# The sort stage of a graph network: 16-bit offsets in SBUF, a halved reduction and wider relus on ScalarE

## The chip, the core and the metric

The kernel runs on one core of one Trainium2 chip. The metric is device time in microseconds (us): the median of three runs of the whole kernel. The engines are named as the profile names them: PE is TensorE's matmul side, PEld its weight load, DVE is VectorE, ACT is ScalarE, POOL is GpSimd and SP is SyncE.

## The reference, cut to what matters

A graph of 12,500 nodes with 64 features and 412,500 edges goes through two message-passing layers, each behind a layer norm. Both layers sum a value of each edge into the node named by `src`:

```python
e_rowsum = jax.ops.segment_sum(edge_e, edge[0], num_segments=N)[:, None]
h_prime = jax.ops.segment_sum(edge_e[:, None] * h_e[edge[1]], edge[0], num_segments=N)
...
aggr = jax.ops.segment_sum(msg, src, num_segments=N)
```

The kernel does these sums chunk by chunk of 128 nodes. To that end it first sorts the edges by chunk (`src` divided by 128: 98 real chunks and one for padding), writing a record of 8 words per edge (position in the chunk, the other node's chunk and position, four attributes) into its sorted place in `rec_d`. The sort is the stage that the change touches; all later stages read its records.

## The kernel before

**Tiling of the sort.** The edges lie as 128 partitions by 3224 columns. A supertile is 26 columns (`J`), 3328 edges; there are 124 supertiles (`NS`), and the loops on all engines run over them, two at a time with two sets of buffers (`b` is 0 or 1). `NC` is 99 chunks.

**One supertile on DVE** (function `supertile`, lines 646 to 695, all in one order written by hand, most instructions waiting for the one before through `need`):

- Lines 649 to 652 take the counts of the supertile's edges per chunk from PSUM (`RT`, written by PE) and scan them into start offsets `INC`.
- Line 653 adds to `INC` the counts of edges in earlier partitions: `A2`, two groups of 99 offsets, 32-bit floats in PSUM.
- Line 658 signals `l_rdy`, on which POOL waits before it spreads the *previous* supertile.
- Line 659 multiplies the flags `B` (a one-hot over chunks for each of 26 columns: 26 by 99 in bf16, in SBUF) with `A2` into `prod` (32-bit floats in SBUF). Line 663 sums `prod` over the 99 chunks, so each edge has its offset in `sel`.
- Line 664 adds `wp` (rank among equal neighbours), lines 665 to 672 split the result in segment and lane and signal `seg_rdy`, on which ACT waits.
- Line 674 makes the lane one-hot `OHL`; `flags` (line 614) compares for the next supertile's `B`; line 681 makes 10 of the 26 segment one-hots of 512 columns in `DH` and signals `d_rdy`.
- `before` (lines 622 to 628) computes the next `wp`; lines 686 to 692 compute destinations; `take_out` (lines 636 to 640) copies the previous supertile's placed records out of PSUM.

**ACT** (`segments`, lines 776 to 789) makes the other 16 one-hots (`ACTD`), each as Square of (segment minus column), line 781, and then as Relu of (1 minus that), line 787, 16 instructions of 512 columns each, and signals `da_rdy`.

**POOL** (`spread`, `scatter`): waits for `l_rdy`, multiplies the record's pieces by the lane one-hot (line 830, 624 elements a partition; line 832, 2496 elements; both read two tensors in SBUF), signals `e_rdy`, then issues four indirect DMAs (line 844) that write the supertile before that to `rec_d`, then splits the next attributes in three bf16 pieces (lines 813 to 822).

**PE** (`ranks`, `place`): `place` waits for `e_rdy`, `d_rdy` and `da_rdy`, runs 4 groups of 27 matmuls (lines 747 and 749), then `ranks` runs 78 matmuls on `B` (lines 731 to 737) for the supertile two further, and signals `rt_rdy`, on which line 649 waits.

Of the kernel before, what the change touches and what calls it, by code (L numbers as in the profile page):

```python
# [8 lines left out]
BF16 = mybir.dt.bfloat16  # L9
I32 = mybir.dt.int32  # L10
U16 = mybir.dt.uint16
ALU = mybir.AluOpType
ACT = mybir.ActivationFunctionType
AX = mybir.AxisListType.X
# [35 lines left out]
def build(nc, x, src, dst, attr, w0t, wm1, bm1, gm1, betm1, wm2, bm2, gm2, betm2,  # L50
# [14 lines left out]
    with ctx:  # L65
# [41 lines left out]
        def take(words, dt=F32):  # L107
            a = big[:, top[0]:top[0] + words]
            top[0] += words
            assert top[0] <= BIG, top[0]  # L110
            return a if dt == F32 else a.bitcast(dt)
# [290 lines left out]
        late_at = top[0]  # L402
        EX = [take(J * CH * L // 2, BF16) for _ in range(2)]
        EX4 = [e.rearrange("p (j c l) -> p j c l", c=CH, l=L) for e in EX]
        JNC = J * NC // 2
        B = [HA[:, 3 * COLS + b * JNC:3 * COLS + (b + 1) * JNC].bitcast(BF16) for b in range(2)]
        assert 3 * COLS + 2 * JNC <= NC * (D + AGW)
        B3 = [x.rearrange("p (j c) -> p j c", c=NC) for x in B]
        prod = take(J * NC)
        late_end = top[0]  # L410
        attb = [take(J * 4) for _ in range(2)]
        rem = take(J * 4)
# [9 lines left out]
        stage = [take(NW * L * REC) for _ in range(2)]  # L422
        stage4 = [z.rearrange("p (w l c) -> p w l c", l=L, c=REC) for z in stage]
        ix = [take(NW, I32) for _ in range(2)]
        ACTD = 16
        iota_w = take(WS // 2, BF16)
        crow = take(NW * CH * L // 2, BF16)
        crow4 = crow.rearrange("p (w c l) -> p w c l", c=CH, l=L)
# [38 lines left out]
        RT = [ps[:, b * 512:b * 512 + 384] for b in range(2)]  # L467
        Y = [ps[:, 1024 + b * 512:1024 + b * 512 + NW * CH * L] for b in range(2)]
        Y4 = [y.rearrange("p (w c l) -> p w c l", c=CH, l=L) for y in Y]
        A2 = ps[:, 2048:2048 + 2 * NC].rearrange("p (g c) -> p g c", g=2)  # L470
        l_f = ps[:, 2560:2560 + J]
        zps = ps[:, 2560 + J:2561 + J].to_broadcast([P, NC])

# [13 lines left out]
        with nc.Block() as block:  # L487
# [37 lines left out]
            def _(v):  # L525
# [50 lines left out]
                for c, value in enumerate((-1.0, float(N // P * P), float(N % P))):  # L576
                    v.memset(crow4[0:1, :, c, :], value)
                v.memset(ANC[:, 0:1], 0.0)
                v.memset(ps[:, 2560 + J:2561 + J], 0.0)
                v.memset(ANC[:, NC + 1:NC + 2], float(DUMP + MID))  # L580
                link(v.memset(INC[:, 0:1], float(-MID)))
# [22 lines left out]
                def need(n):  # L604
                    v.wait_ge(s_c, n)
# [5 lines left out]

                def flags(b, s):

                    n = go(v.tensor_tensor(B3[b], iota_b[:, 0:NC].unsqueeze(1).to_broadcast([P, J, NC]),
                                           S[:, ds(s * J, J)].unsqueeze(2).to_broadcast([P, J, NC]), ALU.is_equal))
                    need(n)
                    v.sem_inc(b_rdy, 1)

# [27 lines left out]
                def supertile(b, s, first=False, last=False):  # L646
                    consume(v, rt_rdy)
                    n_all = RT[b][:, 256:256 + NC]
                    need(go(v.tensor_scalar(n_i, n_all, float(L - 1), None, ALU.add)))
                    need(go(v.tensor_scalar(n_i, n_i, 3, 3, ALU.logical_shift_right, ALU.logical_shift_left)))  # L650
                    need(go(v.tensor_copy(n8, n_i)))
                    need(go(v.tensor_tensor_scan(INC[:, 1:NC + 1], n8, zps, float(-MID), ALU.add, ALU.add)))
                    a2 = go(v.tensor_tensor(A2, INC[:, 0:NC].unsqueeze(1).to_broadcast([P, 2, NC]),
                                            RT[b][:, 0:256].rearrange("p (g c) -> p g c", g=2)[:, :, 0:NC], ALU.add))
                    go(v.tensor_tensor(gpos[1 - b], gpos[b], n_all, ALU.add))
                    need(a2)
                    if not first:
                        v.sem_inc(l_rdy, 1)
                    n = go(v.tensor_tensor(prod.rearrange("p (g j c) -> p g j c", g=2, j=GJ),
                                           B[b].rearrange("p (g j c) -> p g j c", g=2, j=GJ),  # L660
                                           A2.unsqueeze(2).to_broadcast([P, 2, GJ, NC]), ALU.mult))
                    need(n)
                    need(go(v.tensor_reduce(sel, prod.rearrange("p (j c) -> p j c", c=NC), AX, ALU.add)))
                    need(go(v.tensor_tensor(q_i, sel, wp[b], ALU.add)))
                    sg = go(v.tensor_scalar(sg_i, q_i, 3, None, ALU.arith_shift_right))
                    li = go(v.tensor_scalar(l_i, q_i, L - 1, None, ALU.bitwise_and))
                    need(sg)
                    seg = go(v.tensor_copy(seg_f[b], sg_i))
                    need(li)
                    lf = go(v.tensor_copy(l_f, l_i))  # L670
                    need(seg)
                    v.sem_inc(seg_rdy, 1)
                    need(lf)
                    need(go(v.tensor_tensor(OHL[b], iota_b[:, 0:L].unsqueeze(1).to_broadcast([P, J, L]),
                                            l_f.unsqueeze(2).to_broadcast([P, J, L]), ALU.is_equal)))
                    if not last:
                        flags(1 - b, s + 1)
                    if first:
                        v.wait_ge(s_cast, 5)
                    for j in range(J - ACTD):  # L680
                        n = go(v.tensor_scalar(DH[b][:, j * WS:(j + 1) * WS], iota_w, seg_f[b][:, j:j + 1], None, ALU.is_equal))
                    need(n)
                    v.sem_inc(d_rdy, 1)
                    if not last:
                        before(1 - b, s + 1)
                    need(go(v.tensor_tensor(ANC[:, 1:NC + 1], gpos[b], INC[:, 0:NC], ALU.subtract)))
                    need(go(v.tensor_tensor(STEP, ANC[:, 1:NC + 2], ANC[:, 0:NC + 1], ALU.subtract)))
                    for w in range(NW):
                        n = go(v.scalar_tensor_tensor(out=hit3[:, w, :], in0=INC, scalar=g8[:, w:w + 1], in1=STEP,
                                                      op0=ALU.is_le, op1=ALU.mult, accum_out=dsum[:, w:w + 1]))  # L690
                    need(n)
                    go(v.tensor_tensor(dest[b], dsum, g8, ALU.add))
                    if not first:
                        take_out(1 - b)
                    settle()
# [17 lines left out]
            def _(t):  # L713
# [14 lines left out]
                def ranks(b):  # L728
                    consume(t, b_rdy)
                    for j in range(GJ):  # L730
                        t.matmul(RT[b][:, 0:NC], tri_b, B3[b][:, j, :], start=(j == 0), stop=(j == GJ - 1))
                    for j in range(GJ, J):
                        t.matmul(RT[b][:, 128:128 + NC], tri_b, B3[b][:, j, :], start=(j == GJ), stop=False)
                    for j in range(GJ):
                        t.matmul(RT[b][:, 128:128 + NC], ones_b, B3[b][:, j, :], start=False, stop=(j == GJ - 1))
                    for j in range(J):
                        m = t.matmul(RT[b][:, 256:256 + NC], ones_b, B3[b][:, j, :], start=(j == 0), stop=(j == J - 1))
                    m.then_inc(rt_rdy, 1)

                def place(b):  # L740
# [21 lines left out]
            @block.scalar  # L762
            def _(a):
                a.wait_ge(s_v, 1)
                a.activation(Hd, I0, ACT.Copy).then_inc(s_cast, 1)
                a.wait_ge(s_v, 4)
                a.activation(S, I0, ACT.Copy).then_inc(s_cast, 1)
                a.wait_ge(s_hist, 1)
                a.wait_ge(s_v, 8)
                a.activation(PC[:, :, 0], I0, ACT.Copy, bias=1.0).then_inc(s_cast, 1)  # L770
                a.activation(PC[:, :, 1], I1, ACT.Copy, scale=-1.0).then_inc(s_cast, 1)
                a.activation(PC[:, :, 2], s_i, ACT.Copy, scale=-1.0).then_inc(s_cast, 1)

                a.wait_ge(s_cast, 5)

                def segments(b):
                    consume(a, seg_rdy)
                    consume(a, da_free[b])
                    for n in range(ACTD):
                        j = J - ACTD + n  # L780
                        a.activation(DH[b][:, j * WS:(j + 1) * WS], iota_w, ACT.Square, scale=-1.0,  # L781
                                     bias=seg_f[b][:, j:j + 1]).then_inc(s_sq, 1)
                    for n in range(ACTD):
                        j = J - ACTD + n
                        a.wait_ge(s_sq, n + 1)
                        o = DH[b][:, j * WS:(j + 1) * WS]
                        last = a.activation(o, o, ACT.Relu, scale=-1.0, bias=1.0)  # L787
                    last.then_inc(da_rdy, 1)
                    a.sem_inc(s_sq, -ACTD)
                with a.Fori(0, NS // 2) as i:  # L790
                    for b in range(2):
                        segments(b)
# [1476 lines left out]
```

## Time and profile before

| what | value |
|---|---|
| median of three runs | 14630.19 us (14626.67 to 14637.61) |
| the profiled execution, span from its first to its last instruction | 14632.4 us |
| DVE busy over the whole span | 8187.7 us (56%) |
| POOL busy | 9920.3 us (68%) |
| PE busy | 6029.0 us (41%) |
| ACT busy | 4342.3 us (30%) |

The profile shows nothing outside that span: its own time is the span, 14632.4 us, which lies within the three runs. The shares are means over stages with quite different limits; the sort is the stretch from about 322 to 2855 us, and what bounds it is read from its own rows. In the timeline rows below the columns are start, duration (us), engine, line, operation, output and inputs, count, and in brackets the engine's idle time before it with what ended it; when several instructions of a line follow each other they are merged into one row, its duration running from the first start to the last end.

### The profile page before, as it was taken

To read this page: it belongs to the slowest core of one execution; us is meant where nothing else is said; L and a number is where in the kernel's file an instruction comes from. 1 tells how busy PE (TensorE), PEld (TensorE's weight loads), DVE (VectorE), ACT (ScalarE), POOL (GpSimd) and SP (SyncE) were. 2 spreads that over 40 slices of the span, in tenths; PEclk is the share of its full clock that TensorE was granted. 3 is DMA by queue.
4 is the path that set the end of the run, shared out by engine and by line. 5 is a ranking of instruction groups with operands and counts; after the bars stand their busy time and mean duration, and the time that the engine had idled before them with its cause. 6 is when DMAs were issued, how large, how long until landed. Compare 5 with 4: busy or idle time off the path is not lost. (4 is left out here: it accounts for less than half of the span.)

```text
span 14632.4 us, 190137 instructions
## 1 busy us (share of the span) xinstructions
PE 6029.0 (41%) x50077; PEld 4977.9 (34%) x50078; DVE 8187.7 (56%) x17597; ACT 4342.3 (30%) x8364; POOL 9920.3 (68%) x10588
## 2 busy tenths in 40 slices
PE   3555555411111111111179633333333333288998
PEld 3555545411111111111078522222222222136997
DVE  6999999733343334343288844444444444367776
ACT  1888888700000000000079500000000000054334
POOL 0666666677777777777567467777777777604774
PEclk6777777755555555555589866666666666699999
DMA  2000000133333333333634332333333333574332
GB/s 67 9 9 9 9 9 9 26 88 88 88 87 88 88 88 87 88 87 88 66 124 152 93 80 81 81 81 81 81 81 81 81 82 83 67 239 139 106 106 78
DMA packets 1142542, 1160.65 MB, mean 79 GB/s; under 512 B 688977, under 2 KB 832977, under 8 KB 1142226
## 3 DMA queue, kind: packets, MB, share of 16 engines
q1 hardware_dynamic: 845842, 680.39, 16.6%
q0 software_dynamic: 235008, 248.13, 10.8%
q10 hardware_dynamic: 61632, 231.44, 4.0%
q8 instruction: 24, 0.39, 0.0%
q14 instruction: 36, 0.29, 0.0%
HBM read 872.56 MB, written 286.75 MB: 79 GB/s over the span
## 5 line engine op out<-in xcount | busy, mean ns | idle before, releaser
L1606 POOL DMA_INDIRECT big<-b_d,big x3424 | 3279.4, 958 | 1238.8 <-issue 980.1
L1092 POOL DMA_INDIRECT big<-h_d,big x3424 | 3308.5, 966 | 1061.7 <-issue 989.6
L1146 PE MATMUL ps<-big 128*128 x3424 | 653.2, 371 | 3788.7 <-PEq L147 3784.8
L1146 PEld LDWEIGHTS ps<-big 128*128 128x128 bf16 x3424 | 500.7, 164 | 3940.9 <-issue 3940.9
L1680 PE MATMUL ps<-big 128*128 x3424 | 565.6, 316 | 2902.3 <-PEq L147 2902.2
L1177 DVE TENSOR_TENSOR HA<-big 128x1024 f32<-128x1024 f32 x214 | 262.2, 1225 | 2528.0 <-DVEq L147 2526.6
L1680 PEld LDWEIGHTS ps<-big 128*128 128x128 bf16 x3424 | 409.3, 156 | 3219.4 <-issue 3219.3
L1929 POOL TENSOR_SCALAR big<-iota_f,big 128x128 f32<-128x128 f32 x1498 | 877.7, 609 | 847.6 <-DMA big<-rec_d 534.3
L1719 DVE TENSOR_TENSOR big<-ps,big 128x1024 f32<-128x1024 f32 x214 | 262.0, 1224 | 2024.2 <-DVEq L147 2024.2
L781 ACT ACTIVATE big<-big 128x512 bf16<-128x512 bf16 x1984 | 1228.9, 708 | 280.4 <-ACTq L147 280.4
L1100 ACT ACTIVATE big<-big 128x16 int32<-128x16 f32 x214 | 49.3, 230 | 4237.4 <-ACTq L147 4237.4
L787 ACT ACTIVATE big<-big 128x512 bf16<-128x512 bf16 x1984 | 1042.2, 614 | 0.0
L844 POOL DMA_INDIRECT rec_d<-big x496 | 839.2, 1692 | 282.1 <-POOLq L147 154.0
L1615 ACT ACTIVATE big<-big 128x16 int32<-128x16 f32 x214 | 49.1, 229 | 3123.1 <-ACTq L147 3123.1
L749 PE MATMUL ps<-big 128*128 128x120 bf16 x12896 | 956.1, 249 | 0.0
L749 PEld LDWEIGHTS ps<-big 128*128 128x128 bf16 x12896 | 932.3, 117 | 0.0
L1312 POOL TENSOR_SCALAR big<-iota_f,big 128x128 f32<-128x128 f32 x856 | 687.6, 818 | 331.6 <-DMA big<-rec_d 294.5
L1387 PE MATMUL ps<-big 128*128 128x128 f32 x6848 | 815.9, 277 | 101.7 <-DVE big L1312 89.0
L1387 PEld LDWEIGHTS ps<-big 128*128 128x128 f32 x6848 | 782.7, 192 | 134.7 <-issue 132.7
L1723 DVE TENSOR_REDUCE ps<-ps 128x256 f32<-128x768 f32 x856 | 820.5, 959 | 0.0
L2005 PE MATMUL ps<-big 128*128 128x64 f32 x6848 | 788.4, 273 | 2.0 <-DVE big L1929 1.9
L2005 PEld LDWEIGHTS ps<-big 128*128 128x128 f32 x6848 | 781.9, 192 | 2.2 <-issue 2.2
(405 smaller groups left out, 14622.3 us busy)
## 6 DMA issues: line engine op xcount, KB each, us to landing
big<-e_d SPq DMA_DIRECT2D x428, 512.0 KB, 3.2
rows_d<-big ACTq DMA_DIRECT2D x214, 544.0 KB, 2.8
big<-rows_d SPq DMA_DIRECT2D x214, 544.0 KB, 3.3
HA<-slots_d SPq DMA_DIRECT2D x214, 512.0 KB, 3.7
big<-slots_d SPq DMA_DIRECT2D x214, 512.0 KB, 4.5
e_d<-big ACTq DMA_DIRECT2D x214, 512.0 KB
big<-rec_d SPq DMA_DIRECT2D x860, 64.0 KB, 3.0
big<-h_d,big POOLq DMA_INDIRECT x3424
```

Source lines behind the costliest of these rows:

```text
L749: m = t.matmul(o, DH[b][:, j * WS + w * P:j * WS + (w + 1) * P], EX[b][:, j * CH * L:(j + 1) * CH * L], start=False, stop=(j == J - 1))
L781: a.activation(DH[b][:, j * WS:(j + 1) * WS], iota_w, ACT.Square, scale=-1.0, bias=seg_f[b][:, j:j + 1]).then_inc(s_sq, 1)
L787: last = a.activation(o, o, ACT.Relu, scale=-1.0, bias=1.0)
L844: gp.indirect_dma_start(rec_d, bass.IndirectOffsetOnAxis(ix[b][:, w:w + 1], 0), stage[b][:, w * L * REC:(w + 1) * L * REC], None).then_inc ...
L1092: gp.indirect_dma_start(G[g][:, t * ROW:(t + 1) * ROW], None, h0_d, bass.IndirectOffsetOnAxis(idx[g][:, t:t + 1], 0)).then_inc(gath[g], 16)
L1146: m = t.matmul(XS[h][:, n, 0:3 * D + 3], OT3[g % 2][:, o, :], T0[:, ds(chunks[o // 2] * TW, 3 * D + 3)], start=True, stop=True)
L1387: m = t.matmul(ps[:, o:o + P], O4[g][:, n * P:(n + 1) * P], G0[g][:, n * ROW:n * ROW + P], start=(n % 2 == 0), stop=(n % 2 == 1))
L1606: gp.indirect_dma_start(G[g][:, t * D:(t + 1) * D], None, b_d, bass.IndirectOffsetOnAxis(idx[g % 2][:, t:t + 1], 0)).then_inc(gath[g], 16)
L1680: m = t.matmul(XST[q % 2][:, n // 2, n % 2, :], OT3[g % 2][:, o, :], T1[:, ds(chunks[o // 2] * (3 * D), 3 * D)], start=True, stop=True)
L1723: v.tensor_reduce(x, XSQ[q % 2], AX, ALU.add).then_inc(s_e, 1)
L1929: last = eng.tensor_scalar(u1.O[b][:, n * P:(n + 1) * P], iota_f[:, :], u1.rec[b][:, n * REC:n * REC + 1], None, ALU.is_equal)
L2005: m = t.matmul(ps[:, o:o + D], u1.O[b][:, n * P:(n + 1) * P], MSG[b][:, n * D:(n + 1) * D], start=(n % 2 == 0), stop=(n % 2 == 1))
```

## The change

Four things change in the sort stage.

- Flags and `prod` get rows of 100 (`NCP`) in place of 99; the matmuls still read 99 of them.
- `A2` moves from PSUM, 32-bit floats, to SBUF, 16-bit integers (`A2f`, cleared once ahead of the loop). `prod` becomes 16-bit integers. The product on line 659 therefore reads two tensors in SBUF, all operands 2 bytes wide.
- The sum over 99 chunks becomes an addition of the second 50 columns of each row to the first 50, in place, and a sum over 50.
- ACT makes 17 one-hots instead of 16, DVE 9 instead of 10; ACT's 16 Relus of 512 columns become two, over 9 and 8 segments (4608 and 4096 columns).

```diff
+        NCP = NC + 1
+        assert NCP % 4 == 0
+        JNC = J * NCP // 2
...
-        prod = take(J * NC)
+        prod = take(J * NCP // 2, I16)
+        prod3 = prod.rearrange("p (j c) -> p j c", c=NCP)
...
-        ACTD = 16
+        ACTD = 17
+        HALF = (ACTD + 1) // 2
...
-        A2 = ps[:, 2048:2048 + 2 * NC].rearrange("p (g c) -> p g c", g=2)
+        A2f = take(NCP, I16)
+        A2 = A2f.rearrange("p (g c) -> p g c", g=2)
...
-                    n = go(v.tensor_tensor(B3[b], iota_b[:, 0:NC].unsqueeze(1).to_broadcast([P, J, NC]),
-                                           S[:, ds(s * J, J)].unsqueeze(2).to_broadcast([P, J, NC]), ALU.is_equal))
+                    n = go(v.tensor_tensor(B3[b], iota_b[:, 0:NCP].unsqueeze(1).to_broadcast([P, J, NCP]),
+                                           S[:, ds(s * J, J)].unsqueeze(2).to_broadcast([P, J, NCP]), ALU.is_equal))
...
-                    a2 = go(v.tensor_tensor(A2, INC[:, 0:NC].unsqueeze(1).to_broadcast([P, 2, NC]),
+                    a2 = go(v.tensor_tensor(A2[:, :, 0:NC], INC[:, 0:NC].unsqueeze(1).to_broadcast([P, 2, NC]),
...
-                                           A2.unsqueeze(2).to_broadcast([P, 2, GJ, NC]), ALU.mult))
+                                           A2.unsqueeze(2).to_broadcast([P, 2, GJ, NCP]), ALU.mult))
                     need(n)
-                    need(go(v.tensor_reduce(sel, prod.rearrange("p (j c) -> p j c", c=NC), AX, ALU.add)))
+                    need(go(v.tensor_tensor(prod3[:, :, 0:NCP // 2], prod3[:, :, 0:NCP // 2],
+                                            prod3[:, :, NCP // 2:NCP], ALU.add)))
+                    need(go(v.tensor_reduce(sel, prod3[:, :, 0:NCP // 2], AX, ALU.add)))
...
-                    for n in range(ACTD):
-                        j = J - ACTD + n
-                        a.wait_ge(s_sq, n + 1)
-                        o = DH[b][:, j * WS:(j + 1) * WS]
+                    for n, m in ((0, HALF), (HALF, ACTD)):
+                        a.wait_ge(s_sq, m)
+                        o = DH[b][:, (J - ACTD + n) * WS:(J - ACTD + m) * WS]
                         last = a.activation(o, o, ACT.Relu, scale=-1.0, bias=1.0)
```

## Rows read from the trace of the kernel before

**Rows 1.** Stretches, 322 to 2855 us: each engine's busy time, granted clock, DMA
```profile
core 0: us, PE busy (x) PEld busy (x) DVE busy (x) ACT busy (x) POOL busy (x), PEclk, DMA share, GB/s
322.00:2855.00 2533.00, 1328.76 (x21279) 1313.37 (x21279) 2304.26 (x5324) 2253.72 (x3958) 1734.96 (x1354) 0.75 0.03 9
```

**Rows 2.** One line's instructions, line 649: duration min/median/max, first and last start
```profile
L649 DVE TENSOR_SCALAR big<-ps x124: 260/260/263, 322.0 to 2834.1; 128x99 int32<-128x99 f32 x124
```

**Rows 3.** Timeline of DVE, one supertile in the middle of the sort
```profile
2016.52 0.26 DVE L649 TENSOR_SCALAR big<-ps 128x99 int32<-128x99 f32 x1 [0.46 <-DVEq L147]
...
2018.22 2.83 DVE L659 TENSOR_TENSOR big<-HA,ps 128x2574 f32<-128x2574 bf16 x1
2021.09 2.83 DVE L663 TENSOR_REDUCE big<-big 128x26 f32<-128x2574 f32 x1
2023.96 0.20 DVE L664 TENSOR_TENSOR big<-big 128x26 int32<-128x26 f32 x1
...
2025.28 2.84 DVE L614 TENSOR_TENSOR HA<-iota_b,HA 128x2574 bf16<-128x2574 bf16 x1 [0.17 <-DVE big L674]
2028.27 3.38 DVE L681 TENSOR_SCALAR big<-big 128x512 bf16<-128x512 bf16 x10
...
2037.14 0.26 DVE L649 TENSOR_SCALAR big<-ps 128x99 int32<-128x99 f32 x1 [0.79 <-DVEq L147]
```

**Rows 4.** Timeline of POOL, the same supertile
```profile
2018.52 1.24 POOL L830 TENSOR_TENSOR big<-HA,big 128x624 bf16<-128x624 bf16 x1 [3.57 <-POOLq L147]
2019.71 4.40 POOL L832 TENSOR_TENSOR big<-big 128x2496 bf16<-128x2496 bf16 x1
2025.35 3.67 POOL L844 DMA_INDIRECT rec_d<-big  x1 [1.23 <-POOLq L147]
2029.33 0.96 POOL L844 DMA_INDIRECT rec_d<-big  x1 [0.30 <-issue]
```

**Rows 5.** Timeline of DVE, the first two supertiles
```profile
329.67 0.19 DVE L664 TENSOR_TENSOR big<-big 128x26 int32<-128x26 f32 x1
...
333.83 2.72 DVE L681 TENSOR_SCALAR big<-big 128x512 bf16<-128x512 bf16 x10
...
347.58 0.46 DVE L664 TENSOR_TENSOR big<-big 128x26 int32<-128x26 f32 x1
...
349.01 2.84 DVE L614 TENSOR_TENSOR HA<-iota_b,HA 128x2574 bf16<-128x2574 bf16 x1
```

**Rows 6.** Timeline of POOL, the first two supertiles
```profile
321.94 0.27 POOL L818 CAST big<-big 128x104 bf16<-128x104 f32 x1 [0.17 <-POOL big L815]
...
343.59 4.40 POOL L832 TENSOR_TENSOR big<-big 128x2496 bf16<-128x2496 bf16 x1
...
349.23 2.76 POOL L818 CAST big<-big 128x104 bf16<-128x104 f32 x1 [0.17 <-POOL big L815]
```

**Rows 7.** Groups by line and shape, DVE, 322 to 2855 us: busy us, mean ns
```profile
L663 DVE TENSOR_REDUCE big<-big 128x26 f32<-128x2574 f32 x124 | 351.3, 2833 | 4.3
...
L628 DVE TENSOR_REDUCE big<-big 128x26 f32<-128x338 bf16 x123 | 62.2, 506 | 4.3
L622 DVE TENSOR_TENSOR big<-HA 128x338 bf16 x120 | 61.3, 511 | 18.0 <-DVE big L681 9.0
...
L626 DVE TENSOR_TENSOR big<-big 128x338 bf16<-128x338 bf16 x123 | 41.3, 336 | 4.3
```

**Rows 8.** Timeline of PE, the same supertile as rows 3
```profile
2024.69 0.26 PE L747 MATMUL ps<-big 128*128 128x120 bf16 x1 [10.04 <-PEq L147]
...
2033.68 1.37 PE L737 MATMUL ps<-HA,big 128*128 128x99 bf16 x26
```

**Rows 9.** Timeline of ACT over two supertiles
```profile
2014.38 8.40 ACT L787 ACTIVATE big<-big 128x512 bf16<-128x512 bf16 x16
2024.86 9.91 ACT L781 ACTIVATE big<-big 128x512 bf16<-128x512 bf16 x16 [2.08 <-ACTq L147]
```

**Rows 10.** Groups by line and shape, ACT, the whole span: busy us, mean ns
```profile
L787 ACT ACTIVATE big<-big 128x512 bf16<-128x512 bf16 x1984 | 1042.2, 614 | 0.0
...
L1970 ACT ACTIVATE big<-big 128x1024 f32<-128x1024 f32 x214 | 222.7, 1041 | 7.6 <-DVE big L2034 7.6
```

More of the change, by code:

```diff
@@ L11 @@
 U16 = mybir.dt.uint16
+I16 = mybir.dt.int16
 ALU = mybir.AluOpType
@@ L404, in build @@
         EX4 = [e.rearrange("p (j c l) -> p j c l", c=CH, l=L) for e in EX]
-        JNC = J * NC // 2
+        NCP = NC + 1
+        assert NCP % 4 == 0
+        JNC = J * NCP // 2
         B = [HA[:, 3 * COLS + b * JNC:3 * COLS + (b + 1) * JNC].bitcast(BF16) for b in range(2)]
         assert 3 * COLS + 2 * JNC <= NC * (D + AGW)
-        B3 = [x.rearrange("p (j c) -> p j c", c=NC) for x in B]
-        prod = take(J * NC)
+        B3 = [x.rearrange("p (j c) -> p j c", c=NCP) for x in B]
+        prod = take(J * NCP // 2, I16)
+        prod3 = prod.rearrange("p (j c) -> p j c", c=NCP)
+        take(J * NC - J * NCP // 2)
         late_end = top[0]
@@ L578, in _ @@
                 v.memset(ANC[:, 0:1], 0.0)
+                v.memset(A2f, 0.0)
                 v.memset(ps[:, 2560 + J:2561 + J], 0.0)
@@ L730, in ranks @@
                     for j in range(GJ):
-                        t.matmul(RT[b][:, 0:NC], tri_b, B3[b][:, j, :], start=(j == 0), stop=(j == GJ - 1))
+                        t.matmul(RT[b][:, 0:NC], tri_b, B3[b][:, j, 0:NC], start=(j == 0), stop=(j == GJ - 1))
                     for j in range(GJ, J):
-                        t.matmul(RT[b][:, 128:128 + NC], tri_b, B3[b][:, j, :], start=(j == GJ), stop=False)
+                        t.matmul(RT[b][:, 128:128 + NC], tri_b, B3[b][:, j, 0:NC], start=(j == GJ), stop=False)
                     for j in range(GJ):
-                        t.matmul(RT[b][:, 128:128 + NC], ones_b, B3[b][:, j, :], start=False, stop=(j == GJ - 1))
+                        t.matmul(RT[b][:, 128:128 + NC], ones_b, B3[b][:, j, 0:NC], start=False, stop=(j == GJ - 1))
                     for j in range(J):
-                        m = t.matmul(RT[b][:, 256:256 + NC], ones_b, B3[b][:, j, :], start=(j == 0), stop=(j == J - 1))
+                        m = t.matmul(RT[b][:, 256:256 + NC], ones_b, B3[b][:, j, 0:NC], start=(j == 0), stop=(j == J - 1))
                     m.then_inc(rt_rdy, 1)
```

## The prediction, on record before the changed kernel ran

> **What bounds the kernel now.** I read the busy times of the sort's stretch first: of 2533 us DVE is busy 2304 and ACT 2254, so either could set the pace, while PE and POOL have much air [rows 1]. Then one line's instructions: line 649 opens a supertile, 124 of them start between 322.0 and 2834.1 us, so a supertile takes 2512.1 / 123 = 20.42 us [rows 2]. Then the timeline of one supertile. On DVE one instruction follows the other with gaps of hundredths, and the longest pause, 0.46 or 0.79 us, is in front of line 649 [rows 3]. It is not PE that is late there: PE's last matmul for that line ends at 2033.68 + 1.37 = 2035.05, and line 649 starts at 2037.14 [rows 8]. ACT pauses 2.08 us before each supertile's first Square [rows 9], POOL 3.57 us before line 830 [rows 4]. So DVE's own list of instructions is the bound, and a microsecond taken from it is worth 123 us, until the next loop binds. That loop runs from line 649 over POOL and PE back to line 649: 2.00 us to line 830's start, 5.59 until line 832 ends at 2024.11, 0.58 to the first matmul, 10.36 to PE's end [rows 3, 4, 8]: 18.53 us and a signal, say 18.75.
>
> The second thing to see is who holds up whom. Line 830 starts 0.3 us behind line 659 and runs through lines 659 and 663 at an even 1.24 and 4.40 us [rows 3, 4]. Those two DVE instructions read one SBUF tensor each, the product's other operand being in PSUM. It is otherwise where a DVE instruction reads two SBUF tensors:
>
> - Line 664 takes 0.19 us with POOL idle. In the second supertile it starts at 347.58 while POOL is still in line 832, and takes 0.46: it ends at 348.04, and line 832 ends at 347.99 [rows 5, 6]. It waited for the POOL instruction's end and finished 0.05 us behind it. In the usual supertile it also ends 0.05 behind line 832 (2024.16 and 2024.11) [rows 3, 4].
> - The other way round, POOL's line 818 takes 0.27 us alone, but 2.76 when line 614 (two SBUF tensors) started 0.22 us ahead of it: it ends at 351.99, line 614 at 351.85 [rows 5, 6]. The first of each supertile's indirect DMAs likewise takes 3.67 us instead of 0.96, started 0.07 us behind line 614 and ended 0.90 behind its end [rows 3, 4].
>
> So a DVE instruction with two SBUF tensors and a POOL instruction that reads SBUF take turns, and whichever comes second waits for the whole of the other.
>
> **The change part by part.** Times below are counted from the start of line 659, per supertile.
>
> *The product.* Its length goes from 2574 to 2600. The nearest row is line 626, a 16-bit product whose second operand is repeated as `A2` is: 338 elements in 0.336 us, where line 622 with the same count takes 0.511 and the reduction of line 628 0.506 [rows 7]. From lines 663 and 628, (2833 - 506) / (2574 - 338) = 1.04 ns an element is the full-price slope; line 626 pays half of it (338 x 0.52 = 0.176, and 0.160 fixed). I take 0.160 + 2600 x 0.52 = 1.51 us, from 2.83; the other bound, if integers mixed with bf16 don't pair, is 2.83 x 2600 / 2574 = 2.86. No row has a 16-bit integer. The Trainium skill (Vector Engine (DVE) Microarchitecture Reference, section 5.1) asks for two-byte operands with a step of one, and not for one type; by it the product takes the lower bound, as line 626 suggests.
>
> *The halving and the reduction.* 1300 elements each: the addition 0.160 + 0.68 = 0.84 (bound 1.51), the reduction 0.15 + 1.35 = 1.51, with 0.035 between, as between lines 659 and 663 [rows 3]; 2.39 in place of 2.83. Alone, with POOL idle, product to line 664 would thus shrink by 1.32 + 0.44 = 1.76 us.
>
> *But product and halving now both read two SBUF tensors*, and POOL's lines 830 and 832 start 0.3 us behind the product by the signal of line 658, which the change leaves in place. Taking turns:
>
> 1. The product holds POOL off until 1.51. Line 830 then runs; a POOL instruction that waited ended 0.90 behind DVE's end for a length of 0.96, and 0.14 for 0.27, so some 0.1 of its start is already done: 1.51 + 1.24 - 0.1 = 2.65.
> 2. The halving, issued at 1.55, waits for line 830, and ends at 2.65 + 0.05 + the rest of its stream, (650 - 26) x 1.04 ns = 0.65: 3.35.
> 3. Line 832, issued meanwhile, waits for the halving: 3.35 + 4.40 - 0.1 = 7.65. The reduction reads one tensor and runs beside it, done at 4.9.
> 4. Line 664 (two SBUF tensors) is issued at 4.9 and waits for line 832: 7.65 + 0.05 = 7.70.
>
> Today line 664 ends at 2024.16 - 2018.22 = 5.94 [rows 3]. So this stretch grows by 1.76 us. The order in step 2 is a choice: between lines 830 and 832 the halving has been waiting, and I let the one that waited go first; no row shows such a hand-over. The Trainium skill (SBUF — State Buffer, "Who interferes with whom") says the same of order, that who issues first holds the port for the whole instruction; by it the halving goes ahead of line 832 and the sum is this one.
>
> *One DVE one-hot less*: ten of line 681 take 3.38 us beside the indirect DMAs and 2.72 with POOL idle [rows 3, 5]. The DMAs' share stays, so one is worth 2.72 / 10 = 0.27 (bounds 0.27 and 0.34). *Flags*: 26 elements more, +0.03. *`A2` written to SBUF* (line 653), the one clearing of `A2f` and the matmuls' wider row pitch: 99 columns are read as before, and line 653 ends ahead of the signal as before; 0, bounds of -0.1 and +0.1.
>
> *ACT*: 17 Squares, 9.91 x 17 / 16 = 10.53; a Relu costs 0.614 for 512 columns and 1.041 for 1024 [rows 10], 0.83 ns a column, so 4.03 and 3.60, 7.63 against 8.40 [rows 9]. ACT goes from 18.31 to 18.16 us, beneath the supertile's length in every case here; it costs and gives nothing, and would bind only under 18.2.
>
> *What is late next*: with POOL's end at 7.65, PE's loop is 1.70 + 7.65 + 0.58 + 10.36 + 0.2 = 20.5, still shorter than DVE's 20.42 + 1.76 - 0.27 + 0.03 = 21.94. Flags and indirect DMAs both shift with line 832 and meet as they do now.
>
> *Sum*: +1.52 us for each of the 123 supertiles behind whose signal POOL spreads (the first gives none): +187. Against the profiled execution's 14632.4 that is 14819, and the runs' median lies 2 us lower: 14817.
>
> **The rivals.**
>
> - *The halving waits for line 832 too* (POOL's two instructions follow each other within 0.04 us, and nothing gets between): line 832 ends at 2.65 + 4.36 = 7.01, halving 7.71, reduction 9.26, line 664 9.48: +3.54 - 0.24 = +3.30, 406 us, 15036. For it speaks how closely POOL issues; against it that a waiting one gets its turn elsewhere.
> - *The halving slips in ahead of line 830*, 0.035 us behind the product: line 832 ends at 7.89, +1.76 in all, 216 us, 14846. Only the order differs.
> - *16-bit integers do not pair*: with both instructions at full price steps 1 to 4 give 2.86, 4.00, 5.38, 9.68 and 9.73, +3.55, 437 us, 15067; product or halving alone, 14983 or 14901. Line 626 speaks against it. This is also the case that the change doesn't do what it says.
> - *Faster: the turns cost nothing here*, because a 16-bit pass or a long POOL instruction yields. DVE falls by 1.76 + 0.24 to 18.4, PE's loop binds at 18.75: 1.67 x 123 = 205, 14425. It decides if the stretch to line 664 stays under 5.94 + 0.24 = 6.18. The Trainium skill (VectorE: DVE Perf Modes, rules for kernel authors) advises dense 16-bit operands in SBUF for its speed, which by itself is this case. Against it stand the two instructions that waited to the very end, line 664's 0.46 above all.
>
> **How the numbers follow.** Turns in either order with paired elements (14817 or 14846): 0.58. Halving behind line 832: 0.15. No pairing in one or both: 0.08. Faster: 0.14. Within 0.2% (29 us, about what a measurement of this kernel can tell from no change), by POOL's turns and DVE's saving cancelling: 0.05. The likeliest case alone spans 14770 to 14870 by its bounds. The range goes from 14750 to 15070 to take in the two slower cases; it leaves out the faster and the equal ones, 0.19. Slower 0.81, same 0.05, faster 0.14.
>
> **What would show it.** Line 649 every 21.9 us; the product at 1.5 us; line 830 lasting some 2.3 us from a start 0.3 behind the product, line 832 some 5; the halving 1.8 us long where 0.84 is its own; the reduction at 1.5; line 664 some 2.7, ending 0.05 behind line 832; two Relus of 4.0 and 3.6 and an ACT pause of nearly 4. Lines 830 and 832 at 1.24 and 4.40 beside a product of 1.5 would prove me wrong, and so would a line 664 under 0.3.

## The result: 158 us slower

The changed kernel takes 14791.53 us (median of four runs, 14789.18 to 14793.91) where the kernel before takes 14633.6 (four runs; the 14630.19 further up is the median of three of them): a ratio of 1.0107, 95% interval 1.0093 to 1.0122. The profiled executions agree: a span of 14787.4 us against 14632.4, +155.0.

A supertile's first DVE instruction, now on line 657, starts from 324.1 to 2989.4 us, 124 times: 2665.3 / 123 = 21.67 us a supertile where it was 20.42 [rows 2]. First and last start lie 2665.3 - 2512.1 = 153.2 us further apart than before, nearly all of the 155.0; the sort also begins 2.1 us later (324.1 against 322.0), and what follows its last supertile takes 0.3 us less.

The changed kernel, one line's instructions:

```profile
L657 DVE TENSOR_SCALAR big<-ps x124: 260/260/261, 324.1 to 2989.4; 128x99 int32<-128x99 f32 x124
```

The changed kernel, timeline of DVE, one supertile in the middle of the sort (lines 667, 671, 673 and 674 are product, halving, reduction and the addition of `wp`; 622 are the flags, 691 the one-hots):

```profile
2033.98 0.26 DVE L657 TENSOR_SCALAR big<-ps 128x99 int32<-128x99 f32 x1 [0.47 <-DVEq L148]
...
2035.67 1.51 DVE L667 TENSOR_TENSOR big<-HA,big 128x2600 int16<-128x2600 bf16 x1
2037.21 1.76 DVE L671 TENSOR_TENSOR big<-big 128x1300 int16<-128x1300 int16 x1
2039.01 1.51 DVE L673 TENSOR_REDUCE big<-big 128x26 f32<-128x1300 int16 x1
2040.55 2.72 DVE L674 TENSOR_TENSOR big<-big 128x26 int32<-128x26 f32 x1
...
2044.39 2.87 DVE L622 TENSOR_TENSOR HA<-iota_b,HA 128x2600 bf16<-128x2600 bf16 x1 [0.17 <-DVE big L684]
2047.40 2.91 DVE L691 TENSOR_SCALAR big<-big 128x512 bf16<-128x512 bf16 x9
```

The changed kernel, timeline of POOL, the same supertile:

```profile
2035.97 2.31 POOL L839 TENSOR_TENSOR big<-HA,big 128x624 bf16<-128x624 bf16 x1 [3.56 <-POOLq L148]
2038.24 4.99 POOL L841 TENSOR_TENSOR big<-big 128x2496 bf16<-128x2496 bf16 x1
2044.46 3.70 POOL L853 DMA_INDIRECT rec_d<-big  x1 [1.23 <-POOLq L148]
2048.47 0.96 POOL L853 DMA_INDIRECT rec_d<-big  x1 [0.30 <-issue]
```

Read the two side by side, from the product's start at 2035.67. The product is short, as the change means it to be: 1.51 us in place of 2.83 [rows 3]. POOL's first multiplication starts 0.30 behind it, but takes 2.31 us where it took 1.24 [rows 4], and ends at 2038.28. The halving is issued at 2037.21 and takes 1.76 us for a length of 0.83; it ends at 2038.97, 0.69 behind the POOL instruction. POOL's second multiplication, begun at 2038.24, takes 4.99 where it took 4.40 and ends at 2043.23. The addition on line 674, 0.19 us of work [rows 5], takes 2.72 and ends at 2043.27. Every instruction that waits ends behind the one that it waits for by its own length less 0.14 or 0.15 us: 1.10 for 1.24, 0.69 for 0.83, 4.26 for 4.40, 0.04 for 0.19. It is as if its first 0.14 us ran ahead and the rest stood still until the other was done. The stretch takes 7.60 us, where it took 5.94 [rows 3], and all the supertiles behind the first are alike: 7.60 to 7.61.

The first supertile shows the same DVE instructions with POOL idle, since POOL spreads nothing yet. The changed kernel, timeline of DVE, first supertile:

```profile
325.73 1.50 DVE L667 TENSOR_TENSOR big<-HA,big 128x2600 int16<-128x2600 bf16 x1
327.27 0.83 DVE L671 TENSOR_TENSOR big<-big 128x1300 int16<-128x1300 int16 x1
328.14 1.51 DVE L673 TENSOR_REDUCE big<-big 128x26 f32<-128x1300 int16 x1
329.68 0.19 DVE L674 TENSOR_TENSOR big<-big 128x26 int32<-128x26 f32 x1
```

Here the stretch takes 4.14 us. So the change does for DVE alone what its instructions promise, 1.8 us less than 5.94, and loses 3.46 us to POOL.

ACT is no part of the loss. The changed kernel, timeline of ACT:

```profile
2032.81 7.54 ACT L796 ACTIVATE big<-big 128x4608 bf16<-128x4608 bf16 x2
2043.97 10.52 ACT L791 ACTIVATE big<-big 128x512 bf16<-128x512 bf16 x17 [3.62 <-ACTq L148]
```

Its work is 18.06 us, 0.25 less than before, and its pause grew from 2.08 [rows 9] to 3.62.

### The profile page after: what moved, and what is told of

Read it like the earlier page. It is cut to its first block and busy times, and to the rows that moved or that the text cites. A ratio compares the mean times of both kernels' runs of the same rounds, so it can differ in the third digit from the quotient of the medians.

```text
span 14787.4 us, 188526 instructions
## 1 busy us (share of the span) xinstructions
PE 6030.2 (41%) x50077; PEld 4978.9 (34%) x50078; DVE 8337.5 (56%) x17598; ACT 4310.4 (29%) x6752; POOL 10077.5 (68%) x10588
## 5 line engine op out<-in xcount | busy, mean ns | idle before, releaser
L791 ACT ACTIVATE big<-big 128x512 bf16<-128x512 bf16 x2108 | 1304.9, 707 | 466.6 <-ACTq L148 466.6
L853 POOL DMA_INDIRECT rec_d<-big x496 | 804.8, 1622 | 283.5 <-POOLq L148 155.5
L796 ACT ACTIVATE big<-big 128x4608 bf16<-128x4608 bf16 x248 | 934.2, 3814 | 0.0
```

Of the source, the lines that this page charges most:

```text
L853: gp.indirect_dma_start(rec_d, bass.IndirectOffsetOnAxis(ix[b][:, w:w + 1], 0), stage[b][:, w * L * REC:(w + 1) * L * REC], None).then_inc ...
```

## The experiments

Nine kernels ran. Each is compared with runs of the kernel before on the same chip, whose median was 14633.6, 14644.51, 14639.0 or 14623.13 us by session, so differences are compared and not totals; the totals in the expectations count from 14630 for the kernel before and from 14791.53 for the changed one. A time per supertile is the distance of the first and the last start of the line that opens one, divided by 123; it is 20.42 us in the kernel before and 21.67 in the changed one.

**1. One operand moved, nothing else (a2_sbuf).** On the kernel before:

```diff
-        A2 = ps[:, 2048:2048 + 2 * NC].rearrange("p (g c) -> p g c", g=2)
+        A2 = take(2 * NC).rearrange("p (g c) -> p g c", g=2)
```

> The kernel before with one edit: the offsets A2 stay 32-bit floats but lie in SBUF, so that the product reads two SBUF tensors; no 16-bit integers, no halving, ACT as before. Turn-taking: the product keeps its 2.83 us, POOL's first multiplication waits for it and ends near 3.9, the second near 8.3, the addition on line 664 ends near 8.35 where it ended at 5.94: +2.3 to +2.4 us a supertile, 14915 to 14935 us. Rival (what costs is the 16-bit integers or the instruction added): no operation is longer by itself, so within 0.2% of the kernel before.

Measured: 14941.84 against 14644.51, ratio 1.0204 (1.0187 to 1.0221), +297 us; 22.79 us a supertile, 2.37 more than the kernel before. Its timelines of POOL and then of DVE:

```profile
2011.50 3.64 POOL L830 TENSOR_TENSOR big<-HA,big 128x624 bf16<-128x624 bf16 x1 [3.89 <-POOLq L147]
2015.11 4.39 POOL L832 TENSOR_TENSOR big<-big 128x2496 bf16<-128x2496 bf16 x1
```

```profile
2011.20 2.84 DVE L659 TENSOR_TENSOR big<-HA,big 128x2574 f32<-128x2574 bf16 x1
2014.08 2.83 DVE L663 TENSOR_REDUCE big<-big 128x26 f32<-128x2574 f32 x1
2016.95 2.59 DVE L664 TENSOR_TENSOR big<-big 128x26 int32<-128x26 f32 x1
```

The product's own time is as before; it only reads its second operand elsewhere. POOL's first multiplication then stands still for as long as the product runs, and line 664 ends at 2019.54, behind POOL's 2019.50. The loss is the place of an operand; no 16-bit integer is needed for it. Nor is it a signal that DVE waits for: from the product to the flags DVE waits for nothing but its own instructions before.

**2. The changed kernel without the halving (no_halving).**

```diff
-                    need(go(v.tensor_tensor(prod3[:, :, 0:NCP // 2], prod3[:, :, 0:NCP // 2],
-                                            prod3[:, :, NCP // 2:NCP], ALU.add)))
-                    need(go(v.tensor_reduce(sel, prod3[:, :, 0:NCP // 2], AX, ALU.add)))
+                    need(go(v.tensor_reduce(sel, prod3, AX, ALU.add)))
```

> The changed kernel without the halving addition: the reduction sums all 100 columns of 16-bit integers. Turn-taking: one turn less between DVE and POOL; POOL's second multiplication follows the first at once and ends near 7.0 from the product's start, line 674's addition at 7.0 in place of 7.60: -0.6 us a supertile, about 14720 us. Rival (durations alone count): the reduction grows from 0.84 + 1.51 to 2.86 us, +0.47 us a supertile, about 14850 us.

Measured: 14731.94 against 14644.51, +87 us (1.0063, 1.0046 to 1.0079), 71 less than the changed kernel's loss; 21.10 us a supertile, 0.57 less than the changed kernel. Its timelines of DVE and then of POOL:

```profile
2014.66 2.86 DVE L671 TENSOR_REDUCE big<-big 128x26 f32<-128x2600 int16 x1
2017.56 2.57 DVE L672 TENSOR_TENSOR big<-big 128x26 int32<-128x26 f32 x1
```

```profile
2013.41 2.31 POOL L837 TENSOR_TENSOR big<-HA,big 128x624 bf16<-128x624 bf16 x1 [3.90 <-POOLq L148]
2015.69 4.39 POOL L839 TENSOR_TENSOR big<-big 128x2496 bf16<-128x2496 bf16 x1
```

The reduction is 1.35 us longer than the halved one, and the supertile is 0.57 shorter: the reduction runs beside POOL's multiplication and costs nothing there, while the halving took a turn of its own.

**3. ScalarE's part alone (act17), and one more (act18).** On the kernel before, the edit of `ACTD` and of the Relu loop as in the change; in act18 `ACTD` is 18.

> The kernel before with the ScalarE part of the change alone: 17 one-hots on ACT, two wide Relus, 9 one-hots on DVE. If DVE's list of instructions is the bound: one one-hot less on DVE, 0.27 to 0.47 us a supertile, 14575 to 14600 us; ACT goes from 18.3 to 18.1 us and stays beneath. Rival (ACT sets the pace, or the later end of a wide Relu holds PE): no change or slower, 14630 us or more.

> As act17 with 18 one-hots on ACT, 8 on DVE. DVE as the bound: twice the gain, 14520 to 14570 us, ACT at 11.15 + 8.06 = 19.2 us against DVE's 19.5 to 19.8. Rival (ACT binds first): no better than with 17.

Measured: act17 14600.94 against 14644.51, -44 us (0.997, 0.996 to 0.9981), 20.03 us a supertile; act18 14564.75, -80 us (0.9946, 0.993 to 0.9963), 19.69 us. DVE's one-hots, of act17 and then of act18:

```profile
2018.91 2.90 DVE L682 TENSOR_SCALAR big<-big 128x512 bf16<-128x512 bf16 x9 [0.16 <-DVE HA L615]
```

```profile
2031.09 2.64 DVE L682 TENSOR_SCALAR big<-big 128x512 bf16<-128x512 bf16 x8 [0.16 <-DVE HA L615]
```

The timeline of ACT in act18:

```profile
2018.88 7.96 ACT L787 ACTIVATE big<-big 128x4608 bf16<-128x4608 bf16 x2
2027.65 11.13 ACT L782 ACTIVATE big<-big 128x512 bf16<-128x512 bf16 x18 [0.82 <-ACTq L147]
```

DVE's one-hots are 0.48 and 0.74 us shorter than before [rows 3], the supertile 0.39 and 0.73, and ACT in act18 still pauses in front of its Squares, 0.82 us here and 0.69 on average. Both beat the kernel before, and act18 is the fastest of all that ran.

**4. The changed kernel without ScalarE's part (after_act16).** `ACTD` is 16 again and Relu one instruction per segment.

> The changed kernel without its ScalarE part: 16 one-hots and 16 Relus of 512 columns on ACT, 10 one-hots on DVE. DVE as the bound: one one-hot more on DVE, 0.27 to 0.47 us a supertile, 14825 to 14850 us. Rival (ACT's wide Relus are part of the loss): faster than the changed kernel.

Measured: 14868.09 against 14639.0, +229 us (1.0158, 1.0141 to 1.0175), 71 more than the changed kernel's loss; 22.18 us a supertile, 0.51 more than the changed kernel and a little more than the 0.27 to 0.47 expected. Its timeline of DVE:

```profile
2018.94 3.37 DVE L690 TENSOR_SCALAR big<-big 128x512 bf16<-128x512 bf16 x10 [0.16 <-DVE HA L621]
```

The half of the change that helps was hiding a good part of the other's cost.

**5. The signal to POOL behind the halving (late_signal).** In the changed kernel:

```diff
-                    if not first:
-                        v.sem_inc(l_rdy, 1)
                     n = go(v.tensor_tensor(prod.rearrange("p (g j c) -> p g j c", g=2, j=GJ),
...
                                             prod3[:, :, NCP // 2:NCP], ALU.add)))
+                    if not first:
+                        v.sem_inc(l_rdy, 1)
```

> The changed kernel with the signal to POOL moved behind the halving, so that product and halving meet no POOL multiplication. Turn-taking with line 674 as what ends last: POOL starts 2.4 us later and runs its 5.6 us at one piece, the addition on line 674 ends near 8.4 from the product's start in place of 7.60: +0.8 us a supertile, about 14885 us. Rival (the halving's wait is what costs): its 0.9 us fall away, about 14680 us.

Measured: 14890.37 against 14639.0, +251 us (1.0172, 1.0155 to 1.0189), 93 more than the changed kernel's loss; 22.47 us a supertile, 0.80 more than the changed kernel. Its timelines of DVE and then of POOL:

```profile
2029.07 1.50 DVE L665 TENSOR_TENSOR big<-HA,big 128x2600 int16<-128x2600 bf16 x1
2030.61 0.83 DVE L669 TENSOR_TENSOR big<-big 128x1300 int16<-128x1300 int16 x1
2031.59 1.51 DVE L673 TENSOR_REDUCE big<-big 128x26 f32<-128x1300 int16 x1
2033.13 4.39 DVE L674 TENSOR_TENSOR big<-big 128x26 int32<-128x26 f32 x1
```

```profile
2031.89 1.24 POOL L839 TENSOR_TENSOR big<-HA,big 128x624 bf16<-128x624 bf16 x1 [6.34 <-POOLq L148]
2033.09 4.40 POOL L841 TENSOR_TENSOR big<-big 128x2496 bf16<-128x2496 bf16 x1
```

Product and halving run at their own length, and everything is lost again, and more, on line 674. What counts here is when the last DVE instruction of the group gets its turn, not which one waits.

**6. The reduced offsets in PSUM (sel_psum).** In the changed kernel:

```diff
-        sel, seg_f = take(J), [take(J) for _ in range(2)]
+        sel, seg_f = ps[:, 2592:2592 + J], [take(J) for _ in range(2)]
```

> The changed kernel with the reduced offsets (sel) in PSUM, so that the addition on line 674 reads one SBUF tensor. Turn-taking: line 674 no longer waits (0.2 in place of 2.72 us), DVE goes on to the flags, which read two SBUF tensors and wait for POOL's second multiplication in its place, ending near 10.4 us from the product's start in place of 11.6: about -1.2 us a supertile, 14640 to 14660 us, and PE's loop behind the late POOL (20.5 us) stands just under it. Rival (line 674's 2.72 us are not the port's): no change.

Measured: 14767.85 against 14639.0, +129 us (1.009, 1.0073 to 1.0107), only 29 less than the changed kernel's loss; 21.47 us a supertile, 0.20 less than the changed kernel (the intervals of the two losses overlap, so the supertiles tell more here). Both expectations missed. Its timelines of DVE and then of POOL:

```profile
2023.31 0.18 DVE L674 TENSOR_TENSOR big<-ps,big 128x26 int32<-128x26 f32 x1
2023.53 2.49 DVE L675 TENSOR_SCALAR big<-big 128x26 int32<-128x26 int32 x1
```

```profile
2021.00 4.99 POOL L841 TENSOR_TENSOR big<-big 128x2496 bf16<-128x2496 bf16 x1
```

Line 674 is free, as said. The next one, a shift of 26 integers with a single input, waits instead: 2.49 us where it takes 0.18 in the changed kernel. It ends at 2026.02, 0.03 behind POOL's second multiplication (2025.99). So it isn't only instructions with two SBUF inputs that take turns; a one-input integer instruction from SBUF to SBUF does too. The kernel before seems to have such cases already: of its ten one-hots on line 681, one input each, the tenth takes 0.54 us where the ninth takes 0.34, and it ends at 2031.65, 0.09 behind the third indirect DMA. Not every instruction with one input waits: the reduction on line 673 takes 1.51 us with POOL idle and beside POOL's second multiplication alike. What tells the two kinds apart is not shown.

**7. The small integers in PSUM as well (chain_psum).** On top of sel_psum:

```diff
-        q_i, sg_i, l_i = (take(J, I32) for _ in range(3))
+        q_i, sg_i, l_i = (ps[:, 2624 + 32 * k:2624 + 32 * k + J].bitcast(I32) for k in range(3))
```

> As sel_psum, with the integers behind it (q_i, sg_i, l_i) in PSUM too, so that no instruction between the reduction and the flags reads SBUF through a second port. Turn-taking: the wait moves on to the flags, the next DVE instruction with two SBUF tensors; they end near 10.4 us from the product's start in place of 11.6, -1.2 us a supertile, 14640 to 14660 us; PE's loop behind the late POOL, 20.5 us, is then as long. Rival (the wait is that of these small instructions themselves): about as sel_psum, 14765 us.

Measured: 14626.74 against 14623.13, ratio 1.0001 (0.9991 to 1.0011): +4 us, 154 less than the changed kernel's loss. Its timelines of DVE, POOL and PE:

```profile
2020.60 1.51 DVE L667 TENSOR_TENSOR big<-HA,big 128x2600 int16<-128x2600 bf16 x1
...
2025.48 0.19 DVE L674 TENSOR_TENSOR ps<-ps,big 128x26 int32<-128x26 f32 x1
2025.71 0.19 DVE L675 TENSOR_SCALAR ps<-ps 128x26 int32<-128x26 int32 x1
...
2026.81 4.07 DVE L622 TENSOR_TENSOR HA<-iota_b,HA 128x2600 bf16<-128x2600 bf16 x1 [0.17 <-DVE big L684]
...
2039.47 0.26 DVE L657 TENSOR_SCALAR big<-ps 128x99 int32<-128x99 f32 x1 [0.78 <-DVEq L148]
```

```profile
2023.17 4.99 POOL L841 TENSOR_TENSOR big<-big 128x2496 bf16<-128x2496 bf16 x1
```

```profile
2037.85 1.34 PE L747 MATMUL ps<-HA,big 128*128 128x99 bf16 x26
```

The wait moved on to the flags, 4.07 us in place of 2.87. They end at 2030.88, 10.28 us behind the product's start; in the changed kernel it was 11.59 (2047.26 - 2035.67). With that the changed kernel's loss is undone, and the supertile stands at 20.45 us. PE's loop is by then as long as DVE's list, as expected: PE's last matmul ends at 2039.19, 0.28 us before the next supertile opens, and over the sort 0.22 on average, where the kernel before left 1.48.

**8. All of it, and no halving (nohalf_chain18).** The edits of 2 and 7, and 18 one-hots on ACT.

> 16-bit product and a plain reduction (no halving), the small instructions in PSUM as in chain_psum, 18 one-hots on ACT. Turn-taking: POOL ends near 7.0 us, the flags wait for it and end near 9.7, where the kernel before has 9.9; DVE would need some 19.6 us, PE's loop 1.7 + 7.0 + 0.58 + 10.4 + 0.2 = 19.8: 14555 to 14575 us, no better than act18 (14565). Rival (the saved DVE time counts in full): DVE at 18.6, 14420 us.

Measured: 14620.74 against 14623.13, ratio 1.0 (0.9991 to 1.001); 20.43 us a supertile. It was to come some 60 us lower. Its timelines of DVE, POOL and PE:

```profile
2017.09 1.51 DVE L667 TENSOR_TENSOR big<-HA,big 128x2600 int16<-128x2600 bf16 x1
...
2022.87 3.91 DVE L622 TENSOR_TENSOR HA<-iota_b,HA 128x2600 bf16<-128x2600 bf16 x1 [0.17 <-DVE big L682]
...
2035.87 0.26 DVE L657 TENSOR_SCALAR big<-ps 128x99 int32<-128x99 f32 x1 [1.66 <-DVEq L148]
```

```profile
2019.66 4.40 POOL L839 TENSOR_TENSOR big<-big 128x2496 bf16<-128x2496 bf16 x1
```

```profile
2024.63 0.26 PE L755 MATMUL ps<-big 128*128 128x120 bf16 x1 [9.39 <-PEq L148]
2024.68 2.80 PE L757 MATMUL ps<-big 128*128 128x120 bf16 x26
2027.28 0.30 PE L755 MATMUL ps<-big 128*128 128x120 bf16 x1
2027.38 2.57 PE L757 MATMUL ps<-big 128*128 128x120 bf16 x26
...
2034.38 1.34 PE L745 MATMUL ps<-HA,big 128*128 128x99 bf16 x26
```

The turns came as expected: POOL ends 6.97 us and the flags 9.69 us behind the product's start. DVE now pauses 1.66 us in front of the supertile, and it is PE that ends last, at 2035.72, 0.15 before DVE goes on. The bound has changed hands, as expected; but PE took 11.09 us from its first matmul to its last, not 10.36 [rows 8], since its second group of matmuls still ran at nearly the pace of the first (2.57 and 2.80 us). The granted TensorE clock shows it: 0.50 in the first group, the lower of its two levels (1.2 GHz), 0.54 on average in the second, and 1.00 (2.4 GHz) from the third on, where the supertile of [rows 8] had 0.84 in the second already. PE had been idle before its first matmul in both, 9.39 and 10.04 us. Why the clock rose later here stays open. Nor was 10.36 a good size: over the sort of the kernel before PE takes 10.78 us on average (10.08 to 11.69), and with that the expected loop of 19.8 us would have been 20.3, near the 20.43 measured.

## Why the prediction was right, step by step

- *DVE as the bound* held: DVE's pauses in front of line 657 add up to 79.5 us over the sort, in the kernel before to 80.4; act17 and act18 turned most of the DVE time that they saved into kernel time, and after_act16 gave it back.
- *The product pairs its elements, integers included*: 1.51 us forecast, 1.51 measured; the halving 0.84 and 0.83, the reduction 1.51 and 1.51. The Trainium skill (Vector Engine (DVE) Microarchitecture Reference, section 5.1) asks for two-byte operands of no particular type; the trace agrees, with bf16 times int16 at 1.51 us for 2600 elements.
- *The turns*: forecast ends of 2.65, 3.35, 7.65 and 7.70 us behind the product's start, measured 2.61, 3.30, 7.56 and 7.60. a2_sbuf isolates the cause in one operand's place, at +2.37 us forecast as +2.3 to +2.4. The rule behind them was too narrow: it asked for two SBUF tensors, and sel_psum shows a one-input instruction in a turn. No step of the sum hung on that, because line 674, with two, comes before the one-input instructions and takes the whole wait.
- *Who goes first between POOL's two multiplications*: no row of before showed it. It is the one that waited: the halving ended between them, and line 841 paid 4.99 for 4.40, while with nothing waiting (no_halving, line 839) the second one takes 4.39. The Trainium skill (SBUF — State Buffer, "Who interferes with whom") lets whoever issues first hold the port for its whole instruction; the trace agrees, the halving having been issued 1.03 us ahead of line 841. The rival in which the halving waits for both falls. The order was a choice, called one, and it came true.
- *Two sizes were off.* One one-hot less was sized at 0.27 us on the ground that the DMAs' share stays; ten took 3.38 [rows 3], nine take 2.91, so it was worth 0.47. The tenth was one of those held up by an indirect DMA (0.54 us), and went with its wait. The stretch grew by 1.66 and not 1.76: the part of a waiting POOL instruction that is done ahead was taken as 0.1 us and is 0.14, twice in the sum. Together: 1.66 - 0.47 + 0.03 = 1.22 a supertile, against a forecast of 1.52 and 1.25 measured. Over 123 supertiles the forecast was 33 us too high. Its total, 14817, lies only 25 above 14791.53, because three small things went the other way: the median of before rose by 3 us with the fourth run, the runs' medians are 3 further apart than the profiled spans, and the sort began 2 later. That much is luck.
- *The faster rival* would have had its way if POOL had been idle: the first supertile shows its DVE stretch at 4.14 us. But where the small instructions were freed of the wait, in chain_psum and nohalf_chain18, it went on to the flags, and POOL's later end (6.97 us behind the product's start in the latter, 5.89 in the kernel before [rows 3, 4]) went on to PE, so that 20.4 us a supertile was all that remained. This rival's floor of 18.75 us was also too low, since it took PE's 10.36 us from one supertile where the average is 10.78.

## What to carry to other kernels

Before moving an operand from PSUM to SBUF to make a DVE instruction shorter, look at what POOL runs at that moment. Here the second SBUF input made the two take turns, and most of DVE's wait fell on the last instruction of the group, not on the one that was changed. Starting POOL later did not take the wait away (late_signal). Small operands in PSUM took it from the small instructions (chain_psum); it passed to the flags, and the loop that contains the delayed POOL work came to be the next bound. No run kept 16-bit offsets in PSUM, so whether the product gets shorter without a second SBUF input is not shown. When a change has several parts, time each alone: here the ScalarE part was worth 44 us (80 with one more segment), and the other cost some 229.

## What the runs showed of the hardware that was not expected

- A one-input integer instruction on 26 elements, SBUF to SBUF, took 2.49 us and ended 0.03 behind POOL's multiplication (sel_psum, line 675); with input and output in PSUM it took 0.19 beside the same multiplication (chain_psum).
- An instruction that waits for its turn ends behind the other by its own length less 0.14 or 0.15 us, on DVE and on POOL, for lengths from 0.19 to 4.40 us (the changed kernel, lines 839, 671, 841 and 674).
- Two wide Relus, of 4608 and 4096 columns, took 7.54 us where 16 of 512 took 8.40 [rows 9]: 0.9 us saved with one segment more.
